# Two layer-1 chunks, some relus and the idle matmuls placed anew in a recommendation tower

### Which function is being tuned?

```python
# 26 table lookups of 512 ids, one row of 128 numbers each; x is 512 x 128
e = stack([tbl_f[ids[:, f]] for f in range(26)], axis=1)      # 512 x 26 x 128
combined = concatenate([e, x[:, None, :]], axis=1)            # 512 x 27 x 128
z = einsum('bfd,bgd->bfg', combined, combined)[:, triu_i, triu_j]   # 351 pairs
h = concatenate([z, x], axis=1)                               # 512 x 479
h = maximum(h @ W_top1 + b_top1, 0)                           # 479 x 512
h = maximum(h @ W_top2 + b_top2, 0)                           # 512 x 256
y = h @ W_top3                                                # 256 x 1
```

### What was edited?

On TensorE's list one layer-1 chunk of tile 1 goes from ahead of tile 2's products to behind them. One chunk of tile 2 goes from behind the transposes of tile 3's third block to ahead of them, and one from behind tile 3's early products to ahead of them. The idle matmuls ahead of tile 1's products are three instead of six, and stand ahead of the transposes of tile 2's first block instead of behind them. On ScalarE's list relu 1 of tile 0 goes behind the late copies of tile 1, and relu 2 of tile 1 goes behind the early copies of tile 2.

```diff
-WARM_SECOND = 6
+WARM_SECOND = 3
 ...
 # ScalarE
-            z_copies(act, copy, 1, (0, 1), s_main_a, s_za, [partial(relus, 0, (0, 1)), partial(xt_block, act, copy, 2, 1)],
-                     [partial(relus, 0, (2, 3))])
-            relus(1, (0, 1, 2))
+            z_copies(act, copy, 1, (0, 1), s_main_a, s_za, [partial(relus, 0, (0,)), partial(xt_block, act, copy, 2, 1)],
+                     [partial(relus, 0, (1, 2, 3))])
+            relus(1, (0, 1))
             ahead(act, copy, 3).then_inc(s_xp, 1)
-            z_copies(act, copy, 2, (0, 1), s_main_a, s_za, [partial(relus, 1, (3,))])
+            z_copies(act, copy, 2, (0, 1), s_main_a, s_za, [partial(relus, 1, (2, 3))])
 ...
 # TensorE
             last_lookup(P, B)
-            transposes(2, 0)
             pe.wait_ge(s_found, K - 1)
             stay_warm(0, WARM_SECOND)
+            transposes(2, 0)
             z_done(1)
 ...
             ready_for_layer1(1)
-            chunks(1, (0, 1, 2))
+            chunks(1, (0, 1))
             transposes(2, 4)
             transposes(2, 5)
             ready_for_products(2)
             products(2, range(COUPLES), *whole).then_inc(s_gram, 1)
-            chunks(1, (3,))
+            chunks(1, (2, 3))
             transposes(3, 0)
             layer2_all(1)
             transposes(3, 1)
             ready_for_layer1(2)
-            chunks(2, (0,))
+            chunks(2, (0, 1))
             transposes(3, 2)
-            chunks(2, (1,))
+            chunks(2, (2,))
             ready_for_products(LAST, EARLY_BLOCKS)
             products(LAST, range(COUPLES), 1, LATE_COLS).then_inc(s_gram, 1)
-            chunks(2, (2, 3))
+            chunks(2, (3,))
             transposes(LAST, 3)
             layer2_all(2)
```

### Where does the old version spend its time?

The page is one execution under the profiler, slowest core; times in us unless marked ns, Lnnn a source line. Parts: engine busy times, 40 slices in busy tenths (PEclk is TensorE's granted clock), DMA queues, the critical chain, the costliest instruction groups (busy, mean ns, idle before and its releaser), DMA issues.

```text
span 108.8 us, 2807 instructions
## 1 busy us (share of the span) xinstructions
PE 99.9 (92%) x1095; PEld 85.7 (79%) x1095; DVE 70.6 (65%) x190; ACT 73.7 (68%) x172; POOL 69.4 (64%) x80
## 2 busy tenths in 40 slices
PE   4999999999999989999799979969984999999991
PEld 4779866868777657899699978959964899989980
DVE  3199999999999999776970595530598207410501
ACT  5399889999989497756997597168596107730640
POOL 3777777767777777777777777677777677200000
PEclk9999999999999999999999999999999999999999
DMA  2999999999321211232212222112211222100000
GB/s 48 355 297 401 392 371 243 179 326 334 125 74 48 50 48 48 56 71 53 53 48 55 62 59 48 48 48 57 68 50 48 57 54 48 51 6 0 0 6 1
DMA packets 6497, 11.94 MB, mean 110 GB/s; under 512 B 2693, under 2 KB 3461, under 8 KB 6483
## 3 DMA queue, kind: packets, MB, share of 16 engines
q1 hardware_dynamic: 4163, 7.01, 20.9%
q0 software_dynamic: 2304, 4.72, 16.3%
q10 hardware_dynamic: 16, 0.02, 0.1%
HBM read 11.74 MB, written 0.00 MB: 108 GB/s over the span
## 4 chain that ended last, share of the span: by engine, by line
PE 63%; POOL 17%; issue 7%; DVE 6%; DMA 2%; POOLq 1%; ACT 1%; DVEq 0%
PE hid L566 24%; POOL rows L354 17%; PE gram L601 11%; PE hid L610 7%; PE tp L585 5%; PE gram L548 3%; PE hid L626 3%; DMA rows<-tbl,idx 2%; PE hid L630 2%; DVE zt L266 2%; PE hid L575 2%; PE tp L620 2%; PE hid L620 2%; DVE zt L274 1%; POOLq L116 1%
## 5 line engine op out<-in xcount | busy, mean ns | idle before, releaser
L354 POOL DMA_INDIRECT rows<-tbl,idx x72 | 68.5, 951 | 23.0 <-issue 21.3
L566 PE MATMUL hid<-hot,part 128*128 128x512 f32 x112 | 29.5, 411 | 0.3 <-ACT part L362 0.2
L473 DVE TENSOR_TENSOR hot<-gram,row_no 128x512 fp32r<-128x512 f32 x42 | 26.2, 677 | 2.7 <-PE gram L548 2.7
L362 ACT ACTIVATE zt<-gram 5x96 f32<-5x96 f32 (+8 forms) x80 | 18.2, 228 | 14.1 <-PE gram L601 13.2
L566 PEld LDWEIGHTS hid<-hot,part 128*128 128x128 f32 x112 | 21.0, 196 | 5.4 <-DVE hot L473 1.0
L610 PE MATMUL hid<-zt,w_sb 128*128 128x128 f32 x150 | 19.2, 280 | 2.2 <-ACT zt L362 1.6
L601 PEld LDWEIGHTS gram<-xt 128*64 128x64 f32 x640 | 19.3, 138 | 2.5 <-DVE xt L238 1.2
L601 PE MATMUL gram<-xt 128*64 128x52 f32 (+1 forms) x640 | 20.1, 223 | 1.2 <-DVE xt L238 1.0
L610 PEld LDWEIGHTS hid<-zt,w_sb 128*128 128x128 f32 x150 | 17.7, 192 | 3.0 <-ACT zt L362 1.8
L266 DVE COPY zt<-gram 14x96 f32<-14x96 f32 (+3 forms) x32 | 8.2, 257 | 14.6 <-PE gram L601 14.3
L362 ACT ACTIVATE xt<-found 128x1280 f32<-128x1280 f32 (+2 forms) x8 | 13.2, 1685 | 0.1
(11 more groups left out here) (42 smaller groups left out, 67.2 us busy)
## 6 DMA issues: line engine op xcount, KB each, us to landing
tbl<-picked_tables SPq DMA_DIRECT2D x8, 512.0 KB, 8.3
w_sb<-w SPq DMA_DIRECT2D x5, 256.0 KB, 12.9
rows<-tbl,idx POOLq DMA_INDIRECT x72, 2.6
w_sb<-w SPq DMA_DIRECT2D x1, 512.0 KB, 14.7
found<-x_p SPq DMA_DIRECT2D x1, 256.0 KB, 6.6
zt<-dot SPq DMA_DIRECT2D x16, 0.1 KB
w_sb<-w SPq DMA_DIRECT2D x1, 128.0 KB, 10.7
b_sb<-b SPq DMA_DIRECT2D x1, 128.0 KB, 11.6
```

The costliest lines, as they stand in the source:

```text
L354: pool.indirect_dma_start(rows[:, t % 2, row_of(p), :], None, tables[f][:, :], bass.IndirectOffsetOnAxis(ap=idx[:, t, f:f + 1], axis=0),). ...
L362: return act.activation(dst, src, ACT.Copy)
L473: dve.tensor_tensor(hot[:, k % 2, c, :], dve_ids(k), row_no[:, c:c + 1].to_broadcast([P, B]), ALU.is_equal).then_inc(s_hot, 1)
L566: last = pe.matmul(lookup_bank(k), part[:, i, n, c, :], hot[:, i, c, :], start=n == 0 and c == 0, stop=n == 1 and c == ROWS_EACH - 1)
```

### How long did it take before?

| | |
|---|---|
| time, median of 3 runs | 110.89 us (110.52 to 112.07) |
| profiled execution | 110.72 us, span 108.8 us |
| TensorE matmul busy | 99.9 us, 92% of the span |
| VectorE, ScalarE, GpSimd busy | 70.6, 73.7, 69.4 us |
| a gather on GpSimd (L354) | 72 of 951 ns, 0.30 us of issue between them |
| a layer-1 relu (L429) | 15 seen, mean 366 ns |
| granted TensorE clock | 9 tenths or more in all 40 slices |

### Did it help?

The kernel now needs 0.93% more time.

The changed kernel takes 111.86 us as the median of 20 runs (111.31 to 113.41), the kernel before 110.83 us beside it (110.36 to 112.25): a ratio of 1.0093, 95% interval 1.0069 to 1.0117. That is about 1.0 us slower.

What follows compares the result with a forecast made beforehand. GpSimd's gathers and ScalarE's job order set the pace, TensorE waiting on both. Products about 0.2 later, copies 0.3 to 0.4 more, then two chunks put early products and the end about 0.9 later: 111.7 us, range 110.6 to 112.3.

Steps and rivals of the forecast that it cites:

- One relu behind the late copies stalls TensorE about 1.25 us at chunk 3 of tile 0: Chunk 3 of tile 0: relu 1, behind ScalarE's eight late copies of tile 1, ends near 65.9; TensorE stalls about 1.25 us.
- So tile 2's products start about 0.2 us later, at 73.7: Tile 2's products, at 73.46 before: stall of 1.25 us, about 1.15 given back by tile 1's moved chunk; start about 0.2 later.
- One more relu delays ScalarE's late and low copies of tile 2 by 0.3 to 0.4 us: ScalarE after tile 2's products: two relus instead of one add 0.3 to 0.4 us; layer 1 of tile 2 starts near 83.2.
- The transposes start near 85.55 because two chunks stand ahead of them: Tile 3's third block: two chunks, about 2.3 us, stand ahead; transposes begin near 85.55 instead of 84.58, rows already there.
- The early products move by about 0.9 us: Tile 3's early products: another chunk fills the gap during VectorE's copy as before, so they start about 0.9 us later.
- The chunk taken from behind the early products gives nothing back: Layer 1 of the last tile, at 94.97: waits for ScalarE's low copies, ending 94.72, which hang on the early products; no gain.
- The idle matmuls give nothing: Ahead of tile 1's products: idle matmuls and moved transposes give nothing, since those products wait for the z copies anyway.
- The case named for "not slower": Smaller stall, tile 2's products 0.5 to 1 us earlier, third block waiting only for its rows: 110.7 us.

### Why was the prediction right in its time and wrong in its route?

The time came out as forecast: 111.86 us measured, 111.7 predicted, about 1.0 us slower. Three of its steps were wrong, and what replaced them happened to be of the same size, so the agreement is in good part luck.

The main cause is a late row; that TensorE comes later is the smaller part. The transposes of tile 3's third block need the row of a gather that GpSimd issues near 82.1 us in every trace. In the two profiled executions of the changed kernel, the quicker of 111.54 and the slower of 113.07 us, a transfer of instructions on DMA queue 8, a block of 16,384 bytes, starts at 83.11 and 83.49 us, where before it started at 84.93. One of the gather's 16 packets of 4,096 bytes then starts only as that block ends, and the row lands 3.28 and 3.78 us after its issue instead of 2.56. The transposes start at 85.18 and 86.02 instead of 84.58, and the end follows them by 24.1 to 24.3 us in all eight traces. TensorE itself came to them at 84.87 and 85.24, so of the 0.60 and 1.44 us by which they start later it spent the last 0.31 and 0.78 waiting for the row alone.

Runs on both sides bear this out. In the five traces, of the changed kernel and of variants, in which the block started between 83.1 and 84.0, the row landed 3.2 to 3.9 us after its issue; in the three in which it started at 77.97, 84.81 and 84.93, 2.5 to 2.6. Four idle matmuls put into the kernel before ahead of layer 1 of tile 2, with no real work moved, made the row land 3.23 us after its issue, and the span 109.85 instead of 108.8 in the median. The changed kernel with its idle matmuls put back had the row in time in its trace. It took 111.12 us in the median, not 111.9, with the kernel before at 110.59 beside it: about half of the loss is gone, and what is left fits the 0.47 us by which the transposes of that trace still start later, with TensorE busy on both chunks until then.

Step by step:

- *One relu behind the late copies stalls TensorE about 1.25 us at chunk 3 of tile 0.* It did, by 1.08 and 1.14 us in the two executions.
- *So tile 2's products start about 0.2 us later, at 73.7.* Wrong: they started at 72.87 and 73.25, earlier than the 73.46 of before. The stall was the forecast one, but it did not all count: in the quicker execution the wait of 0.62 us ahead of chunk 2, which the kernel before had, was gone, and the transposes behind chunk 3 started at 65.80 against 65.79. The chunk that left the stretch was then a gain until the last transposes ahead of the products waited for a copy of VectorE, or in the slower execution for a row.
- *One more relu delays ScalarE's late and low copies of tile 2 by 0.3 to 0.4 us.* Right against the start of the products: from there to the end of these copies it took 9.04 us before (82.50 less 73.46) and 9.45 after (79.55 plus 2.77 less 72.87). As the products started earlier, layer 1 of tile 2 started at 82.37 and 82.74, not at 83.2.
- *The transposes start near 85.55 because two chunks stand ahead of them: the rows are there, TensorE isn't.* This is the step that failed. It took the landing of the row, 84.53 before, as untouched by the change, but the row landed at 85.14 and 85.97, after TensorE was through with both chunks. With the chunks of tile 2 back in their old places TensorE waited 1.83 us for the row and started no earlier, at 86.03. The moved chunks and relus by themselves, where the row was in time, cost 0.47 us at the transposes, not 0.97, and 0.3 us of span (109.1 against 108.8). Single executions of the changed kernel with more idle matmuls came down to 108.7 and 108.8, without a trace, so it need not cost even that.
- *The early products move by about 0.9 us.* They moved by 0.60 and by 1.44 (86.88 and 87.72 against 86.28), with the row.
- *The chunk taken from behind the early products gives nothing back, since layer 1 of the last tile waits for ScalarE's low copies.* Right but for the reason: of the 0.60 us the quicker execution still had 0.49 when that layer started (95.46 against 94.97). Before, TensorE works on without a wait from 84.58 into that layer; after, it waits 0.75 us at layer 2 of tile 2 for a relu that stands behind ScalarE's early copies.
- *The idle matmuls give nothing.* Wrong with the rest of the change in place: putting them back took the median from 111.9 to 111.1. By themselves nothing is seen of them: their change alone made a ratio of 1.0005 (0.9940 to 1.0071).

The case named for "not slower" was that tile 2's products start 0.5 to 1 us earlier and the third block waits only for its rows again. Both came about in the quicker execution, the products by 0.59 us, but the rows now land later.

Open is what sets the start of the transfer. Neither the length of TensorE's list nor the chunks decide it alone: idle matmuls changed alone left it at 84.81, put back into the changed kernel they left it at 77.97, and nine more put it at 83.95 where an earlier start was expected. That the held packet and the block stand in line at the same DMA engine is inferred: a packet starts about 15 ns before the block ends in all five late traces, but the trace doesn't name the engine. Nor is it shown why the row lands 1.1 to 1.2 us after its last packet starts there, and 0.5 to 0.7 us after it in the three traces with the row in time.

### What carries over to other kernels?

A wait for a row has two ends: before you count a reordering against it, ask what else the DMA engines move in the two microseconds in which that row is under way, the transfers of instructions among it. A moved or added instruction, even an idle matmul, can shift such a transfer: four idle matmuls moved this one from 84.93 to 83.42 us. So a small loss or gain near a gather that is just in time need not come from the order of the work. Take a second trace, and a variant that changes only idle instructions, before you believe a schedule is worse.

### What was not expected of the hardware?

One gather of 64 KB usually landed 2.5 us after its issue (the median of the second half of the kernel before); with a block of instructions of 16,384 bytes on queue 8 beside it (8 such blocks, 0.13 MB, in the whole changed kernel) the gather that closes the third block took 0.7 to 1.4 us longer in five traces. Fifteen of its 16 packets started within 0.2 to 0.4 us of each other, as in the other three traces, and one started only as the block ended. GpSimd's issue rhythm stayed at 1.25 us a gather meanwhile, so nothing on that engine shows it; only the landing does. In the kernel before, one packet of the gather after that one starts at 86.02, as the block there ends; nobody waits for its rows.

The Trainium skill, "Runtime: NRT & Kernel Launch", section "Instruction fetch mechanics", says that an engine's instructions are refilled in 16 KiB blocks over a DMA queue of its sequencer's own, and that crossing a block boundary is mostly hidden. The size agrees with the trace, 0.13 MB in 8 blocks. Hidden it was not here: beside the gather that closed a block it cost up to 1.4 us of the row's landing, and TensorE, which lost the time, was waiting for that row.
